# Second attention: steps in place of drains on GpSimd, row combining over two groups, query splits ahead of the roots

**Trace summary.** One profiled execution on the slowest core, in us unless ns is written; L12 is line 12 of the kernel. 1 busy time (PEld: TensorE's weight loads), 2 busy tenths in 40 slices (PEclk: granted clock), 3 DMA queues, 4 the chain that ended last, 5 costly groups with the idle time before them and its releaser, 6 DMA issues. The chain is left out here.

```text
span 1244.2 us, 26112 instructions
## 1 busy us (share of the span) xinstructions
PE 1110.4 (89%) x8283; PEld 958.7 (77%) x8284; DVE 719.1 (58%) x1974; ACT 596.1 (48%) x1211; POOL 369.5 (30%) x508
## 2 busy tenths in 40 slices
PE   5899998889999975887786599999999999999997
PEld 3677775479999963554454389999999999999996
DVE  4877786652222246777775755555555555555556
ACT  3576675333323333766675344444444444444432
POOL 6467641024543126455411055000000000000252
PEclk9899999999999995998899789999999999999999
DMA  7775570867777837544660232123223232232132
GB/s 179 170 189 130 139 202 9 320 254 242 222 234 216 246 109 162 96 83 80 102 99 1 101 106 79 56 64 113 77 87 112 63 113 79 86 111 63 50 98 81
DMA packets 84620, 156.33 MB, mean 126 GB/s; under 512 B 11251, under 2 KB 55341, under 8 KB 83776
## 3 DMA queue, kind: packets, MB, share of 16 engines
q1 hardware_dynamic: 67520, 117.54, 35.3%
q0 software_dynamic: 10256, 31.68, 8.9%
q10 hardware_dynamic: 6768, 6.16, 1.5%
HBM read 116.86 MB, written 39.20 MB: 125 GB/s over the span
## 5 line engine op out<-in xcount | busy, mean ns | idle before, releaser
L2288 PE MATMUL e_ps<-xT_e,wp_e 128*128 128x384 f32 (+1 forms) x1344 | 245.2, 331 | 4.0 <-DVE wp_e L2162 4.0
L2288 PEld LDWEIGHTS e_ps<-xT_e,wp_e 128*128 128x128 f32 x1344 | 221.6, 188 | 5.4 <-issue 4.1
L2120 ACT ACTIVATE act_a_e<-e_ps 128x256 f32<-128x256 f32 (+2 forms) x176 | 77.8, 442 | 160.7 <-PE e_ps L2288 153.9
L2218 DVE TENSOR_TENSOR hid_e<-act_a_e,e_ps 128x256 f32<-128x256 f32 (+2 forms) x176 | 87.0, 494 | 115.8 <-ACT act_a_e L2120 98.2
L946 ACT ACTIVATE probs<-att_ps 128x384 f32<-128x384 f32 (+1 forms) x256 | 130.0, 544 | 34.7 <-PE att_ps L1070 24.8
L2124 ACT ACTIVATE hidp_e<-hid_e 128x256 fp32r<-128x256 f32 (+2 forms) x176 | 83.8, 476 | 125.9 <-DVE hid_e L2218 119.0
L2220 DVE TENSOR_TENSOR hidp_e<-hid_e,hidp_e 128x256 fp32r<-128x256 f32 (+2 forms) x176 | 87.8, 499 | 95.4 <-ACT hidp_e L2124 89.6
L2305 PE MATMUL e_ps<-wp_e,hidp_e 128*128 128x256 f32 (+1 forms) x1008 | 138.4, 282 | 2.9 <-DVE xres L2178 1.2
L2305 PEld LDWEIGHTS e_ps<-wp_e,hidp_e 128*128 128x128 f32 (+1 forms) x1008 | 130.6, 184 | 4.9 <-issue 4.1
L2071 POOL DMA_DIRECT2D done<-y_e x7 | 6.2, 890 | 384.8 <-DVE y_e L2202 384.8
L1743 ACT ACTIVATE hid_e<-e_ps,b_ahead 128x128 f32<-128x128 f32 x188 | 53.6, 368 | 122.7 <-PE e_ps L1848 122.7
(11 more groups left out here) (253 smaller groups left out, 1869.3 us busy)
## 6 DMA issues: line engine op xcount, KB each, us to landing
w_e<-in_W SPq DMA_DIRECT2D x47, 512.0 KB
w_e<-in_W SPq DMA_DIRECT2D x57, 384.0 KB, 3.1
ks<-parts SPq DMA_DIRECT2D x96, 128.0 KB, 4.3
qs<-parts SPq DMA_DIRECT2D x96, 128.0 KB, 5.9
parts<-cut SPq DMA_DIRECT2D x24, 384.0 KB, 2.9
w_ahead<-in_W SPq DMA_DIRECT2D x4, 2048.0 KB, 16.8
x_e<-rows SPq DMA_DIRECT2D x8, 768.0 KB, 5.6
done<-y_e ACTq DMA_DIRECT2D x47, 128.0 KB
```

Of the source, the lines that this page charges most:

```text
L2120: act.activation(act_a[:, u % 2, 0:n], ps[:, AB + u % 2, 0:n], ACT.Silu).then_inc(silu_ready, 1)
L2218: dve.tensor_tensor(hid[:, u % 2, 0:n], act_a[:, u % 2, 0:n], ps[:, BB + u % 2, 0:n], ALU.mult).then_inc(mixed, 1)
L2288: last = pe.matmul(ps[:, bank + u % 2, 0:n], weights(lot, c, pw)[:, (b * DC + d) * P:(b * DC + d + 1) * P], xT[:, px, d, t0:t0 + n], start ...
```

**Starting point.**

- median of 3 runs: 1250.6 us (1248.63 to 1253.42)
- the profiled execution's own time, and its span: 1245.9 us, 1244.2 us
- PE, DVE, ACT, POOL busy, of the whole span: 1110.4, 719.1, 596.1, 369.5 us
- from 535 to 557 us, in the second attention: PE, DVE, ACT, POOL busy: 17.42, 14.91, 13.72, 11.59 of 22 us
- granted TensorE clock from 535 to 557 us, and from 636 to 654 us: 0.92, 1.00

**Computes.**

```python
x = x + _L0_xattn_ref(_layernorm(x), ctx, ctx, mask, ...)   # causal
x = x + _L0_ffn_ref(_layernorm(x), ...)                     # 16 experts, top 2
x = x + _L1_xattn_ref(_layernorm(x), ctx, ctx, ...)         # the second attention
x = x + _L1_ffn_ref(_layernorm(x), ...)                     # 7 routed experts, top 2, and a shared one

def _L1_xattn_ref(query, key, value, Wq, bq, Wk, bk, Wv, bv, Wo, bo):
    Q = proj(query, Wq, bq); K = proj(key, Wk, bk); V = proj(value, Wv, bv)
    scores = jnp.einsum('bhqd,bhkd->bhqk', Q, K) / np.sqrt(HEAD_DIM)
    ctx = jnp.einsum('bhqk,bhkd->bhqd', jax.nn.softmax(scores, axis=-1), V)
    return jnp.einsum('bse,ef->bsf', merge_heads(ctx), Wo) + bo
```

**Modification.** GpSimd's drains between dependent small operations become an increment and a wait of one semaphore (`after_step`), in the roots, the closing Newton chain and the query splits of the second attention's batches. The four combines of a batch, all in its first group (g == 0) before, go two to the first and two to the second; the statistics go from the second group to the third, and their averages too. GpSimd splits the queries before it waits for the averages and makes the root. The helpers of the root are shared with the first attention.

```diff
+        def after_step(pool, ins):
+
+            pool_steps[0] += 1
+            ins.then_inc(pool_stepped, 1)
+            pool.wait_ge(pool_stepped, pool_steps[0])
...
-            newton(eng, y, of(mean_var[:, :, 1], at), of(spread), of(bits), a)
-            eng.tensor_tensor(a, of(mean_var[:, :, 0], at), y, ALU.mult)
-            eng.drain()
-            return eng.tensor_scalar(off, a, -1.0, None, ALU.mult)
+            newton(pool, y, of(mean_var[:, :, 1], at), of(spread), of(bits), a)
+            after_step(pool, pool.tensor_tensor(a, of(mean_var[:, :, 0], at), y, ALU.mult))
+            return pool.tensor_scalar(off, a, -1.0, None, ALU.mult)
...
             for _ in range(3):
-                eng.drain()
-                eng.tensor_tensor(a, y, y, ALU.mult)
-                eng.drain()
-                eng.tensor_tensor(a, a, nh, ALU.mult)
-                eng.drain()
-                eng.tensor_scalar(a, a, 1.5, None, ALU.add)
-                eng.drain()
-                eng.tensor_tensor(y, y, a, ALU.mult)
-            eng.drain()
+                after_step(pool, pool.tensor_tensor(a, y, y, ALU.mult))
+                after_step(pool, pool.tensor_tensor(a, a, nh, ALU.mult))
+                after_step(pool, pool.tensor_scalar(a, a, 1.5, None, ALU.add))
+                after_step(pool, pool.tensor_tensor(y, y, a, ALU.mult))
...
                     join_bias(f)
+                if fed(n) and kept:
+                    split_stepwise(pool, f, 0)
                 if ye is not None and normed_ahead(n) or n == 0:
                     pool.wait_ge(spread_ready, n + 1)
                     root(pool, n + NORM, 1 if ye is not None else B - NORM).then_inc(root_ready, 1)
                 if fed(n):
-                    split(pool, f, 0)
+                    if not kept:
+                        split(pool, f, 0)
...
-                        if g == 0 and gathered:
-                            t, c = u % TPB, u // TPB
-                            if u == TPB:
+                        if g < TPB and gathered and u < TPB:
+                            if g and u == 0:
                                 dve.drain()
-                            combine(f, t, c)
-                        if g == 1 and gathered and u < TPB:
+                            combine(f, u, g)
+                        if g == 2 and gathered and u < TPB:
                             if u == 0:
                                 dve.drain()
                             moments(f, u, (1 - j,))
...
-                    if g == 1 and gathered:
+                    if g == 2 and gathered:
                         dve.drain()
                         averages(f, (1 - j,)).then_inc(spread_ready, 1)
```

More of the change, by code:

```diff
@@ L194, in sem @@
             return signal(f"{name}_{layer}")
-        pool_stepped, pool_splits = sem("pool_stepped"), [0]
+        pool_stepped, pool_steps = sem("pool_stepped"), [0]
         measured = sem("measured")
@@ L375, in split_stepwise @@
             whole, r, pt = full[:, j, at], rest[:, at], parts[:, j, at]
-            step = 3 * (pool_splits[0] + 1)
-            pool_splits[0] += 1
             pool.wait_ge(taken[w], f + 1)
@@ L380, in split_stepwise @@
                 pool.wait_ge(parts_stored[j], stored_upto(f - 2))
[L381 to L386, removed]
+            after_step(pool, pool.tensor_copy(pt[:, 0], whole))
+            after_step(pool, pool.tensor_tensor(r, whole, pt[:, 0], ALU.subtract))
+            after_step(pool, pool.tensor_copy(pt[:, 1], r))
             pool.tensor_tensor(pt[:, 2], r, pt[:, 1], ALU.subtract).then_inc(parts_ready[w], 1)
@@ L407, in stats_at, with root @@
             return NT + ring[0] * TPB + t if ring else f * TPB + t
-        def root(eng, f, n):
+        def root(pool, f, n):
             def of(ap, lo=f * TPB):
@@ L415, in root, with newton @@
             y, off, a = of(rstd), of(offset), of(near)
-            newton(eng, y, of(mean_var[:, :, 1], at), of(spread), of(bits), a)
-            eng.tensor_tensor(a, of(mean_var[:, :, 0], at), y, ALU.mult)
-            eng.drain()
-            return eng.tensor_scalar(off, a, -1.0, None, ALU.mult)
-        def newton(eng, y, var, nh, b, a):
-            eng.tensor_scalar(nh, var, LN_EPS, None, ALU.add)
-            eng.drain()
-            eng.tensor_copy(b, nh.bitcast(I32))
-            eng.tensor_scalar(nh, nh, -0.5, None, ALU.mult)
-            eng.drain()
-            eng.tensor_scalar(y.bitcast(I32), b, -0.5, float(MAGIC), ALU.mult, ALU.add)
-            for _ in range(3):
-                eng.drain()
-                eng.tensor_tensor(a, y, y, ALU.mult)
-                eng.drain()
-                eng.tensor_tensor(a, a, nh, ALU.mult)
-                eng.drain()
-                eng.tensor_scalar(a, a, 1.5, None, ALU.add)
-                eng.drain()
-                eng.tensor_tensor(y, y, a, ALU.mult)
-            eng.drain()
+            newton(pool, y, of(mean_var[:, :, 1], at), of(spread), of(bits), a)
+            after_step(pool, pool.tensor_tensor(a, of(mean_var[:, :, 0], at), y, ALU.mult))
+            return pool.tensor_scalar(off, a, -1.0, None, ALU.mult)
+        def newton(pool, y, var, nh, b, a):
+            after_step(pool, pool.tensor_scalar(nh, var, LN_EPS, None, ALU.add))
+            pool.tensor_copy(b, nh.bitcast(I32))
+            after_step(pool, pool.tensor_scalar(nh, nh, -0.5, None, ALU.mult))
+            after_step(pool, pool.tensor_scalar(y.bitcast(I32), b, -0.5, float(MAGIC), ALU.mult, ALU.add))
+            for _ in range(3):
+                after_step(pool, pool.tensor_tensor(a, y, y, ALU.mult))
+                after_step(pool, pool.tensor_tensor(a, a, nh, ALU.mult))
+                after_step(pool, pool.tensor_scalar(a, a, 1.5, None, ALU.add))
+                after_step(pool, pool.tensor_tensor(y, y, a, ALU.mult))
         @block.sync
```

**After the run.** Change in run time: -0.85%.

The changed kernel took 1238.87 us (median of 9 runs), the kernel before 1249.32 us (median of 9 runs beside it): a ratio of 0.9915 with a 95% interval from 0.9897 to 0.9933, 10.4 us less. It is faster, by more than 0.5%. One of the changed kernel's nine runs took 5957.94 us; it is left out of the ratio, and why it was slow is not known.

A forecast was written before the change was run, and what follows sets the result against it. It took no engine as full in the second attention, with TensorE waiting for VectorE's row maxima (21.0 us in 16 waits). Terms 5 + 1.5 + 0.5, about 7 us less, gave 1243.5 us, range 1236 to 1250.5.

The forecast's parts named there:

- Two combines and a drain leave the first group, about 5 us: VectorE, first group of a batch: losing two of four combines and the drain saves 1.2 us a batch, about 5 us.
- The second group is about even: VectorE, second group of a batch: two row statistics are traded for two combines, with about no net change.
- The third group takes the statistics nearly for nothing: Third group of a batch: VectorE stood idle 2.29 us before one reduction, so the added statistics cost nearly nothing.
- Most of the 1.5 us load wait goes: TensorE's wait for the query stack: the split no longer waits for the root, so most of 1.5 us goes.
- The root starts a group later but loses its pause, and is still in time: GpSimd's root: starts about 6 us later, loses a 5.30 us drain, and is done when ScalarE needs it next batch.
- The feared slip of 2 us in each of five batches: Strongest slower case: late root delays ScalarE's normalization, 2 us net in five batches, 1260 us; slower by over 0.5%: 0.05.
- The closing Newton chain gives perhaps 1 us: Closing Newton chain: cheaper steps make it lose perhaps 1 us, by estimate; the sum counted 0.5.

**Why the prediction was right, and where its sum was wrong.**

**The main cause.** The kernel became 10.4 us faster because two limits in the second attention went together. First, the combines in each batch's first group kept TensorE waiting for row maxima; its granted clock then fell, and the second groups ran at a mean granted clock of 0.61 to 0.74, partly at 1.2 GHz. With the whole change they run at 0.84 to 1.00, and the second groups of batches 1 to 4 take 21.2 instead of 29.4 us; the first groups themselves take 23.4 instead of 29.2. Second, GpSimd split the queries behind the root, so that the query stack landed just as it was needed, once 1.5 us too late; with the split ahead, its store is issued 2.2 us before batch 2's first group (535.97 against 538.20) instead of 4.7 us after it (540.44 against 535.77).

Neither part does it alone. Moving the combines and statistics alone made the kernel slower (1253.1 us, ratio 1.0032), with 9.4 us of waiting for the stack and the second groups at full clock in one batch of four. GpSimd's part alone, the semaphore steps and the split ahead of the root with all four combines still in the first group, gave 4 us (ratio 0.9967), with the clock still at 0.74 to 0.79. That the second groups' time is the clock's was shown without moving any combine: seven unread matmuls where TensorE waits, added to GpSimd's part alone, gave the whole gain (1240.1 us, ratio 0.9914), while the same seven in the kernel before gave none (1.0010), since TensorE then waited 7.1 us for the stack.

**The forecast as a whole.** It said 1243.5 us, about 7 us less, and faster as the likeliest outcome. The measured 1238.9 us lies in its range, and the places were right, the sizes were not. That the time still fell into the range is in part luck: the sum put the largest term at nothing, and batches 1 to 4 got 14.2 us shorter, not 7.

**"Two combines and a drain leave the first group, about 5 us."** Right in place and size: 5.8 us over batches 1 to 4. Not all of it is the combines' count: with the split moved but all four combines left in place, the first groups already lost 1.7 us. Why is not shown. The first combine of a batch then took 0.47 to 0.51 instead of 0.71 to 1.09 us, but later ones took longer, and the sixteen together still took 9.9 instead of 10.3 us. How much the shorter first groups are worth in the kernel's time is open too: with GpSimd's part and the unread matmuls they took 28.1 us, and the timed runs were as fast as the changed kernel's.

**"The second group is about even."** This is the step that failed. It counted VectorE's work and took TensorE's speed as fixed. The second groups gave 8.1 us, the largest term, and 6.9 us of it are TensorE's busy time for the same matmuls, 20.8 instead of 27.7 us: the clock. The rest is nearly all one wait of TensorE, 1.4 us in the second group of batch 3 in the kernel before.

**"The third group takes the statistics nearly for nothing."** It held: the third groups took 24.2 instead of 25.5 us. But the reason was misread. The 2.29 us of idle time that it rested on stand ahead of VectorE's first reduction of the next step and were the wait for the query stack itself, passed on by TensorE. The third step's own idle time was 0.25 and 0.88 us.

**"Most of the 1.5 us load wait goes."** The wait went, but 1.5 us was the wrong price for the split's place. That was what the late stack cost while the slow second groups hid the rest; with the combines moved and the split left behind the root, TensorE waited 4.9 us for it and the kernel took 1245.8 us (ratio 0.9980). The split's place is worth some 8 us beside the other parts (0.0065 of 1249).

**"The root starts a group later but loses its pause, and is still in time."** Nearly: in batch 2 the root took 5.3 us instead of 11.2, and ScalarE waited for roots 2.6 us in all, 1.0 us at most. The pause did not go with the drains, though: with drains back in place of the steps the root of that batch took 6.2 us; the gathers had landed by then. With those drains ScalarE waited 7.1 us, and the kernel took 1243.0 us (ratio 0.9932 against 0.9915, not to be told apart by these intervals). The feared slip of 2 us in each of five batches did not come.

**"The closing Newton chain gives perhaps 1 us."** The sum counted half of it, and it gave nothing in this trace. The chain got shorter, but it ended at 678.1 us in the kernel before, while VectorE's last statistics, which the next block needs as well, ended at 683.0.

**What to carry to other kernels.**

Where TensorE waits for another engine once in every round, look at the granted clock of the stretch behind the wait, not only at the wait's length: here the wait's shadow cost more than the wait. A wait of 1.5 us for a load can be the visible end of a limit that is just as long as the one you are about to lift; compare when the load is issued with how far the round will shrink. Where two such limits run side by side, try the two halves of the change together before throwing either away, since one of these halves alone was slower and the other gave 4 of 10 us.

**What the runs showed of the hardware.**

Unread work made TensorE faster. Seven matmuls into an unused bank raised the granted clock of the next group from 0.74, 0.74, 0.66 and 0.61 to 1.00 in all four batches, though the first groups before it were, in sum, as long as ever (29.3 against 29.2 us). The Trainium skill says in "TensorE: Matmul & The Clock Gate", Part 1, that the throttled clock is the default and activity releases it. The trace agrees: with nothing but matmuls added, 0.61 to 0.74 became 1.00.

A drain on GpSimd behind gathers paused it until their rows had landed. In the kernel before with only the combines and statistics moved, the same drain, between the root's first two operations, lasted 0.47 us in one batch and 4.59 us in the next (GpSimd's timeline):

```profile
562.48 0.22 POOL L423 TENSOR_SCALAR spread<-mean_var 128x2 f32<-128x2 f32 x1 [6.31 <-DVE mean_var L672]
563.17 0.18 POOL L425 CAST bits<-spread 128x2 f32<-128x2 int32 x1 [0.47 <-issue]
...
585.20 0.22 POOL L423 TENSOR_SCALAR spread<-mean_var 128x2 f32<-128x2 f32 x1 [1.95 <-DVE mean_var L672]
590.01 0.18 POOL L425 CAST bits<-spread 128x2 f32<-128x2 int32 x1 [4.59 <-issue]
```

The last gather ahead of each was issued at 553.93 and at 581.00 us; the view of that gather tells its landing, first ahead of the short drain, then ahead of the long one:

```profile
DMA to landing us min/median/max: 8.4/8.4/8.4
...
DMA to landing us min/median/max: 8.7/8.7/8.7
```

So the rows landed at 562.4 us, before the short drain began, and at 589.7, 0.29 us before the operation behind the long drain began. The same 0.29 us stand behind the landing in all five pauses of 4.6 to 7.1 us in this kernel and in the kernel before with the unread matmuls. With drains put back into the changed kernel the last gather landed 2.7 to 2.9 us after its issue in batches 1 to 3, and the first drain lasted 0.48 us. That the drain waits for the landing is read from these times; no run changed the landing alone. Each of these kernels also has a drain of 1.8 us in batch 0, begun when the gathers had landed, and what it waited for is not shown.

A tiny VectorE operation can be held by GpSimd. In the kernel before, 8 elements a lane took 1.60 us, where 0.17 us is usual, and ended with a GpSimd addition that had started meanwhile; later the same operation took 1.07 us and ended with an addition that had started before it (VectorE's timeline, then GpSimd's):

```profile
575.53 1.60 DVE L697 TENSOR_SCALAR top_parts<-row_tops 128x8 bf16<-128x8 f32 x1
...
594.76 1.07 DVE L697 TENSOR_SCALAR top_parts<-row_tops 128x8 bf16<-128x8 f32 x1
```

```profile
575.82 1.27 POOL L570 TENSOR_TENSOR xres<-xres,bo_ahead 128x512 f32<-128x512 f32 x1
...
594.37 1.44 POOL L570 TENSOR_TENSOR xres<-xres,bo_ahead 128x512 f32<-128x512 f32 x1
```

The Trainium skill says in "SBUF — State Buffer", "SBUF: two separate sides", that the two engines share a port pair which one of them holds for a whole instruction. The trace agrees with such a hold: the operations ended at 577.13 and 595.83, the additions at 577.09 and 595.81.
